# P times V with v as the stationary operand, rows normalised where P is split, and units ordered by query tile

## The chip, the core and the metric

The kernel runs on one core of a Trainium2 chip, as one program, and the metric is device microseconds of one execution. The program has no collective and no second core, so what the five engines and the DMA queues of this core do is all there is. Before the change the median of three runs is 1249.97 us.

## The reference, cut to what matters

The reference is two transformer layers over x (4 x 256 tokens, width 256) with a context of 4 x 1601 rows. Nearly all of the time goes to the attention of the first layer: 16 query heads in 4 groups that share keys and values, head width 128, keys made of 1601 context rows followed by 256 causal self rows.

```
q = rms_norm(x @ wq) ; k = rms_norm(x @ wk) ; both with rope
k_ctx = rms_norm(ctx @ wk_ctx) ; v_ctx = ctx @ wv_ctx
scores = q . [k_ctx, k] * scale + causal mask
probs  = softmax(scores)
out    = (probs @ [v_ctx, v]) @ wo
```

The rest is a quantised feed-forward, a linear attention, and a mixture of experts; these stand in the "tail" of the program and the change touches only the way into it.

## The kernel before, in words

Work is cut into 16 groups (4 batches x 4 key/value heads), each of 8 units: 4 query heads x 2 query tiles of 128 rows. A unit has a score row block of 128 x 1729 or 128 x 1857 (four PSUM banks, `CHUNKS`; the last bank is 193 columns wide for query tile 0 and 321 for tile 1). Everything that goes into a matmul is split in two float16 parts, high and low, and each product is made of three matmuls: high times high, high times low, low times high (`three`).

Each engine's order is written out by hand, with semaphores between engines. In the loop over units, step u does the following.

- TensorE (PE): the first job of the step, the scores of unit u+2 (`qk`, LAG = 2), the other jobs of the step, then P times V of unit u (`pv`). Jobs are the projections of the next group's keys, values and queries (`piece`), transposes of keys (`kq`), and the output projection of the group before (`out`). Which job stands in which step is the table `JOBS_AT`. The jobs take turns in three PSUM banks; a job first waits until the job that had its bank three places earlier has been copied out (`wait_bank`).
- VectorE (DVE): the four maxima of the scores of unit u+2 (`chunk_max`), the bias of its exponential (`row_max`), then the low part of P of unit u+1 in two pieces (`p_lo`: 512 columns, then 1024), with low parts of the jobs between and after them.
- ScalarE (ACT): the two exponentials of unit u+1 (`exp`, 1024 columns and the rest), the high part of P's first 1024 columns (`p_hi`), and high parts of jobs.
- GpSimd (POOL): the high part of the rest of P, the low part of its last 193 or 321 columns (`split_last`), and norms and rope for the next group's keys and queries.
- SyncE (SP): DMA transposes of both parts of P (`turn`) and of the queries (`turn_queries`).

P is not normalised when it is split. v has a column of ones at place 128, so P times V gives the row sum as column 129; DVE takes the reciprocal (`out_norm`), ACT scales the 128 x 128 result into `o_s` (`o_scale`), PE turns four heads at a time with float32 transposes (`out_proj` with i below 2, line 1470), ACT and DVE split that in two parts, and a second `out_proj` multiplies by wo (i = 2, 3).

The scores live in one set of four banks, so `qk` of a unit waits for the exponentials of the unit before it (`exp_done`). P times V lives in one bank (`OB`).

Of the kernel before, what the change touches and what calls it, by code (L numbers as in the profile page):

```python
# [28 lines left out]
P = 128  # L29
# [19 lines left out]
PSCALE_LN = 10 * float(np.log(2.0))  # L49
# [15 lines left out]
def piece_lo_at(g):  # L65
# [27 lines left out]
LAST_JOBS_AT = [[("mean", 1), ("out", 0), ("out", 1)], [("out", 2), ("out", 3)], [], [], [], [], [], []]  # L93
# [5 lines left out]
POOL_AT = [["q00", "q01"], [(1,), "q10"], ["q11", (2, 3)], ["k", (4, 5)], [(6, 7), (8, 9)], [], [], [(0,)]]  # L99
# [57 lines left out]
LAG = 2  # L157
HALF = 2 * BANK
# [22 lines left out]
def span(lt):  # L181

    return (lt + 1) * P + CREM

# [10 lines left out]
def build(nc, x, ctxT, wq, wk, wv, wo, wk_ctx, wv_ctx, q_norm, k_norm, w_gateT, w_upT, w_downT,  # L195
# [3 lines left out]
    with ExitStack() as ctx:  # L199
# [87 lines left out]
        v_h = sm("v_h", [P, 2, KT_N, DH + 1], F16)  # L287
# [8 lines left out]
        mr = sm("mr", [P, 1], F32)  # L296
        nb = sm("nb", [P, 2], F32)
        rden = sm("rden", [P, 2], F32)
        o_s = sm("o_s", [P, LT, REP, DH], F32)
# [61 lines left out]
        for hf in range(2):  # L361
# [33 lines left out]
        qk_done, mx_part, mx_all, nb_done, exp_done = (  # L395
            sem(n) for n in ("qk_done", "mx_part", "mx_all", "nb_done", "exp_done"))
        p_hi_made, p_lo_made, pool_hi, pool_lo, pv_done, rd_done, o_done = (
            sem(n) for n in ("p_hi_made", "p_lo_made", "pool_hi", "pool_lo", "pv_done", "rd_done", "o_done"))
        turned_hi, turned_lo = ([sem(f"{n}{i}") for i in range(2)] for n in ("turned_hi", "turned_lo"))
        ot_tr, ot_hi, ot_lo, oj_mm, x1_done = (sem(n) for n in ("ot_tr", "ot_hi", "ot_lo", "oj_mm", "x1_done"))  # L400
# [161 lines left out]
        def target(job, g):  # L562

            if job[0] == "out":
                return g - 1
            return g + 2 if job == ("piece", 0) else g + 1

        def runs(job, g):

            if job[0] == "out":  # L570
                return g > 0
            return target(job, g) < NG
# [15 lines left out]
        def bank_user(job, g):  # L588
# [6 lines left out]
            if g == NG - 1:  # L595
                return last_user(XBS[i % LT]) if i < LT else (("out", i - LT), g - 1)
            return user_from(g * len(RING) + RING.index(job) - len(XBS))

        def unit_no(g, u):
            return g * UNITS + u  # L600

# [20 lines left out]
        def wait_bank(pe, job, g):  # L622
# [10 lines left out]
            elif i >= LT:  # L633
                pe.wait_ge(x1_done, g * LT + i - LT + 1)
            else:
                pe.wait_ge(ot_lo, g * 2 + i + 1)
# [555 lines left out]
        def _(sp):  # L1192
# [53 lines left out]
            def turn(g, u):  # L1246

                n, slot = unit_no(g, u), u % 2
                w = CT + u % LT + 1
# [5 lines left out]
                sp.wait_ge(pool_lo, n + 1)  # L1255
# [8 lines left out]
            def group(g, last=False):  # L1264
                for u in range(UNITS):
                    turn(g, u)
                    if u in (3, 5) and not last:
                        turn_queries(u // 2 - 1, g + 1)
# [67 lines left out]
        def _(pe):  # L1336
# [127 lines left out]
            def out_proj(i, g, bank):  # L1464

                kv = g % KVH
                if i < LT:
                    pe.wait_ge(o_done, (g + 1) * UNITS - LT + i + 1)
                    for h in range(REP):
                        last = pe.transpose(PS[:, bank, h * P:(h + 1) * P], o_s[:, i, h, :], ident[:, :])  # L1470
                    last.then_inc(ot_tr, 1)
                    return
                lt = i - LT
                if g == 0:
                    pe.wait_ge(pw_lo, KVH)
                pe.wait_ge(ot_lo, g * LT + lt + 1)
# [6 lines left out]
            def qk(g, u, c, par):  # L1483

                h, lt, n_u = u // LT, u % LT, unit_no(g, u)
# [4 lines left out]
                if u < LT and c == 0:  # L1490
                    pe.wait_ge(turned_q[u], 32 * (g + 1))
# [10 lines left out]
            def pv(g, u, par):  # L1502

                n, slot, tiles = unit_no(g, u), u % 2, value_tiles(u % LT)
# [767 lines left out]
```

## Time and profile before

| | |
|---|---|
| median of 3 runs (lowest, highest) | 1249.97 us (1246.26, 1252.24) |
| profiled execution, from first to last instruction | 1249.8 us |
| PE busy | 1150.7 us, 92% |
| DVE busy | 1013.1 us, 81% |
| ACT busy | 816.0 us, 65% |
| POOL busy | 823.1 us, 66% |
| chain that ended last | PE 70%, DVE 12%, ACT 6%, POOL 5%, DMA 3% |

The page gives the profiled execution's span alone, which is 0.2 us under the median of the runs; sums are made against the span. The 16 groups run from about 130 to 1056 us, and the tail after that. An engine's busy share is an average over stages: the last group has almost no jobs, and other limits than the groups ahead of it. A matmul's printed length is modelled and longer than the time until the next one starts, so the distance from start to start, or the chain of work, gives what a matmul costs in a full queue.

### The profile page before, as it was taken

The numbers are of one execution on the slowest core, as the hardware profiler recorded it, in microseconds if no ns is written. First come the engines' busy times: TensorE is split into PE (matmuls) and PEld (weight loads), VectorE is DVE, ScalarE is ACT, GpSimd is POOL, SyncE is SP. The second block draws the span as 40 slices with busy tenths as digits, with TensorE's granted clock in tenths as the row PEclk, the third lists the DMA queues.
The fourth block names the chain that finished last, engine by engine and source line by source line (L and its number), as shares of the span: only waits on it lengthen the run. The fifth ranks groups of instructions, "written<-read, shape, count | busy, mean of one in ns | idle before, by whom it ended". The sixth has DMA issues, their size and how long they took to land.

```text
span 1249.8 us, 30134 instructions
## 1 busy us (share of the span) xinstructions
PE 1150.7 (92%) x11339; PEld 884.5 (71%) x11339; DVE 1013.1 (81%) x1950; ACT 816.0 (65%) x1897; POOL 823.1 (66%) x1004
## 2 busy tenths in 40 slices
PE   4988799999999999999999999999999987568898
PEld 3976477777778777777777787777777766336556
DVE  6676788988888888888888988889888887996752
ACT  4665577777767777777767677777777644347441
POOL 4884587786869596877869596868768632761132
PEclk9989899999999999999999999999999998789899
DMA  9990579778897778798788888777877999141043
GB/s 264 285 207 26 119 143 175 155 157 169 180 179 158 163 148 154 164 193 169 152 167 143 170 152 166 147 158 156 154 155 155 188 189 252 37 78 25 1 85 85
DMA packets 603889, 188.19 MB, mean 151 GB/s; under 512 B 581312, under 2 KB 596816, under 8 KB 603488
## 3 DMA queue, kind: packets, MB, share of 16 engines
q1 hardware_dynamic: 602720, 182.85, 71.1%
q0 software_dynamic: 1024, 3.42, 0.9%
q8 instruction: 90, 1.47, 0.5%
q14 instruction: 55, 0.45, 0.1%
HBM read 32.72 MB, written 8.26 MB: 33 GB/s over the span
## 4 chain that ended last, share of the span: by engine, by line
PE 70%; DVE 12%; ACT 6%; POOL 5%; DMA 3%; SPq 2%; issue 2%; ACTq 0%; POOLq 0%; DVEq 0%
PE PS L1342 15%; PE PS L1344 14%; PE PS L1343 14%; PE PS L1514 7%; PE PS L1510 6%; PE PS L1511 6%; DVE mx L1903 2%; DMA pT_l<-pl 2%; DVE pl L1923 2%; SPq L1203 1%; ACT pr L1688 1%; PE PS L1461 1%; PE PS L1470 1%; DMA rows_of_l<-ctx 1%; DVE wo_l L968 1%
## 5 line engine op out<-in xcount | busy, mean ns | idle before, releaser
L1903 DVE TENSOR_REDUCE mx<-PS 128x1 f32<-128x512 f32 (+2 forms) x512 | 295.9, 621 | 107.7 <-PE PS L1344 106.3
L1510 PE MATMUL PS<-v_h,pT_h 128*128 128x129 f16 (+1 forms) x1856 | 225.0, 221 | 2.0 <-DMA pT_h<-ph 1.3
L1511 PE MATMUL PS<-v_l,pT_h 128*128 128x128 f16 (+1 forms) x1856 | 224.9, 220 | 0.0
L2156 POOL CAST ph<-pr_end 128x705 f16<-128x705 f32 (+1 forms) x128 | 108.2, 846 | 164.3 <-ACT pr_end L1688 164.2
L1342 PE MATMUL PS<-kT_h,qT_h 128*128 128x512 f16 (+2 forms) x512 | 181.5, 355 | 15.9 <-ACT pr L1688 15.9
L1688 ACT ACTIVATE pr<-PS,nb 128x1024 f32<-128x1024 f32 x128 | 144.5, 1129 | 65.4 <-DVE nb L1911 65.4
L1510 PEld LDWEIGHTS PS<-v_h,pT_h 128*128 128x128 f16 (+1 forms) x1856 | 182.3, 98 | 6.0 <-DMA pT_h<-ph 2.9
L1511 PEld LDWEIGHTS PS<-v_l,pT_h 128*128 128x128 f16 (+1 forms) x1856 | 182.5, 98 | 2.5
L1344 PE MATMUL PS<-kT_h,qT_l 128*128 128x512 f16 (+2 forms) x512 | 180.6, 353 | 0.0
L1343 PE MATMUL PS<-kT_l,qT_h 128*128 128x512 f16 (+2 forms) x512 | 180.5, 353 | 0.0
L1923 DVE TENSOR_TENSOR pl<-pr,ph 128x1024 f16<-128x1024 f32 x128 | 174.9, 1366 | 0.0
L1658 ACT ACTIVATE sq<-PS 128x128 bf16<-128x128 f32 (+1 forms) x368 | 99.2, 284 | 111.7 <-PE PS L1344 111.4
L1514 PE MATMUL PS<-v_h,pT_l 128*128 128x129 f16 (+1 forms) x1856 | 130.4, 221 | 8.6 <-DMA pT_l<-pl 8.3
L1592 ACT ACTIVATE ph<-pr 128x1024 f16<-128x1024 f32 x128 | 137.3, 1072 | 0.0
L1514 PEld LDWEIGHTS PS<-v_h,pT_l 128*128 128x128 f16 (+1 forms) x1856 | 113.6, 98 | 10.1 <-DMA pT_l<-pl 9.9
L1688 ACT ACTIVATE pr_end<-PS,nb 128x705 f32<-128x705 f32 (+1 forms) x128 | 118.1, 923 | 3.7 <-DVE pl L1923 3.7
L1342 PE MATMUL PS<-wc_h,ctx 128*128 128x256 f16 (+1 forms) x416 | 113.7, 273 | 1.6 <-DVE v_l L1885 1.6
L1343 PE MATMUL PS<-wc_l,ctx 128*128 128x256 f16 (+1 forms) x416 | 113.6, 273 | 0.0
L1344 PE MATMUL PS<-wc_h,ctx 128*128 128x256 f16 (+1 forms) x416 | 113.6, 273 | 0.0
L1923 DVE TENSOR_TENSOR pl<-pr_end,ph 128x512 f16<-128x512 f32 x128 | 111.5, 871 | 0.7 <-issue 0.6
L2159 POOL TENSOR_TENSOR pl<-pr_end,ph 128x193 f16<-128x193 f32 (+1 forms) x128 | 96.4, 753 | 20.2 <-DMA pT_l<-pl 1.3
L2129 POOL TENSOR_TENSOR rs<-rs,mhalf 128x4 f32<-128x4 f32 (+1 forms) x97 | 101.2, 1043 | 7.6
(291 smaller groups left out, 2848.8 us busy)
## 6 DMA issues: line engine op xcount, KB each, us to landing
stage<-in_ctxT SPq DMA_DIRECT2D x8, 800.5 KB, 8.1
weights_kept<-relay SPq DMA_DIRECT2D x30, 128.0 KB, 2.2
ctx_kept<-ctx SPq DMA_DIRECT2D x4, 800.5 KB, 10.7
ctx<-ctx_kept SPq DMA_DIRECT2D x8, 400.2 KB, 4.1
relay<-in_w_lanes SPq DMA_DIRECT2D x14, 204.9 KB, 3.6
stage<-in_wq SPq DMA_DIRECT2D x4, 512.0 KB, 4.6
relay<-in_wo SPq DMA_DIRECT2D x4, 512.0 KB, 4.2
pT_h<-ph SPq DMA_TRANSPOSE x128, 3.9
```

Of the source, the lines that this page charges most:

```text
L1342: mm(o, ah, bh, start=start, stop=False)
L1343: mm(o, ah, bl, start=False, stop=False)
L1344: return mm(o, al, bh, start=False, stop=stop)
L1510: mm(PS[:, OB, 0:DH + 1], pT_h[0:rows, slot, t, :], v_h[0:rows, par, v, :], start=t == 0, stop=False)
L1511: mm(PS[:, OB, 0:DH], pT_h[0:rows, slot, t, :], v_l[0:rows, par, v, :], start=False, stop=False)
L1514: last = mm(PS[:, OB, 0:DH + 1], pT_l[0:rows, slot, t, :], v_h[0:rows, par, v, :], start=False, stop=t == len(tiles) - 1)
L1592: copy = lambda o, i, scale=1.0: act.activation(o, i, ACT.Copy, scale=scale)
L1688: act.activation(o, i, ACT.Exp, bias=nb[:, slot:slot + 1], scale=SCALE).then_inc(exp_done, 1)
L1903: dve.reduce_max(mx[:, c:c + 1], PS[:, c, 0:cols(u % LT, c)], AX_X).then_inc(mx_part, 1)
L1923: dve.tensor_tensor(pl[:, slot, at], src, ph[:, slot, at], ALU.subtract).then_inc(p_lo_made, 1)
L2129: last = pool.tensor_tensor(rs[:, 0:n], rs[:, 0:n], mhalf[:, 0:n], ALU.pow)
L2156: pool.tensor_copy(ph[:, slot, HALF:LAST + w], pr_end[:, 0:BANK + w]).then_inc(pool_hi, 1)
```

## The change: what it does

1. P times V is computed transposed. v is the stationary operand and the transposed P the moving one, so the result comes out with the head width on the partitions. The column of ones goes, every matmul of `pv` is 128 columns wide, and the float32 transposes on PE (`out_proj` with i below 2) and `o_s` go with it.
2. The row sums now come from the exponentials (`accum_out`), two sums for each unit. DVE adds them and takes the reciprocal (`row_factor`), and the high and low parts of P are made already normalised: `p_hi` and POOL's `split_last` take the factor, so both wait for `rd_done` and no longer only for an exponential.
3. Two units share the bank `OB`, side by side. After the second of a pair, ACT makes the high part (`attended_hi`) and DVE the low part (`attended_lo`) of 256 columns. `pv` of the next even unit waits until the pair before it has its low part (`ot_lo`).
4. POOL no longer makes a low part of P; DVE's `p_lo` takes 705 or 833 columns as its first piece. POOL makes the low part of the queries instead (`q_lo_part`), and SP turns the queries one step later (after units 4 and 6, was 3 and 5).
5. Units are ordered by query tile (`tile_of`): heads 0 to 3 of tile 0, then of tile 1; before, the tiles alternated.
6. `row_max` is one instruction (the scale is folded into the norm weights), and in DVE's step both pieces of `p_lo` stand ahead of all jobs; before, a job stood between them.
7. `JOBS_AT` has two output jobs where it had four, at other places.

```diff
-JOBS_AT = [[("out", 0), ("out", 1), ("piece", 1)],
-           [("piece", 2), ("piece", 3), ("piece", 4)],
+JOBS_AT = [[("piece", 1), ("piece", 2)],
+           [("piece", 3), ("piece", 4)],
            [("piece", 5), ("q", 0), ("piece", 6)],
-           [("piece", 7), ("piece", 8)],
+           [("piece", 7), ("piece", 8), ("out", 1)],
            [("kq", 5), ("piece", 9), ("kq", 4), ("q", 1)],
            [("kq", 1), ("kq", 2), ("kq", 3)],
-           [("out", 2), ("out", 3)],
+           [("out", 0)],
            [("piece", 0)]]
...
+def tile_of(u):
+    return u // REP
...
+        def pair_before(g, u):
+            return -1 if u % 2 else pair_no(g, u // 2 - 1)
...
             def pv(g, u, par):
-                n, slot, tiles = unit_no(g, u), u % 2, value_tiles(u % LT)
+                n, slot, tiles = unit_no(g, u), u % 2, value_tiles(tile_of(u))
                 pe.wait_ge(turned_hi[slot], 16 * (n // 2) + 16)
...
-                wait(pe, o_done, n)
+                if u % 2 == 0:
+                    wait(pe, ot_lo, n // 2)
+                o = PS[:, OB, slot * P:(slot + 1) * P]
                 for t, (v, rows) in enumerate(tiles):
-                    mm(PS[:, OB, 0:DH + 1], pT_h[0:rows, slot, t, :], v_h[0:rows, par, v, :], start=t == 0, stop=False)
-                    mm(PS[:, OB, 0:DH], pT_h[0:rows, slot, t, :], v_l[0:rows, par, v, :], start=False, stop=False)
+                    mm(o, v_h[0:rows, par, v, :], pT_h[0:rows, slot, t, :], start=t == 0, stop=False)
+                    mm(o, v_l[0:rows, par, v, :], pT_h[0:rows, slot, t, :], start=False, stop=False)
...
-                act.activation(o, i, ACT.Exp, bias=nb[:, slot:slot + 1], scale=SCALE).then_inc(exp_done, 1)
+                act.activation(o, i, ACT.Exp, bias=nb[:, slot:slot + 1], scale=1.0,
+                               accum_out=dsum[:, slot, half:half + 1]).then_inc(exp_done, 1)
...
             def p_hi(g, u):
                 n, slot = unit_no(g, u), u % 2
-                act.wait_ge(exp_done, 2 * n + 1)
+                act.wait_ge(rd_done, n + 1)
...
+            def row_factor(g, u):
+                n, slot = unit_no(g, u), u % 2
+                dve.wait_ge(exp_done, 2 * n + 2)
+                factor = rden[:, slot:slot + 1]
+                link(dve.tensor_scalar(factor, dsum[:, slot, 0:1], dsum[:, slot, 1:2], 1 / PSCALE, ALU.add, ALU.mult))
+                dve.reciprocal(factor, factor).then_inc(rd_done, 1)
...
-            def unit(g, u, next_g, next_u, ahead, job):
+            def unit(g, u, next_g, next_u, ahead, between, job):
                 if ahead:
                     for c in range(CHUNKS):
                         chunk_max(next_g, next_u, c)
                     row_max(next_g, next_u)
+                between()
                 p_lo(g, u, 1)
+                p_lo(g, u, 0)
                 job()
-                p_lo(g, u, 0)
                 job()
...
-                pool.tensor_copy(ph[:, slot, HALF:LAST + w], pr_end[:, 0:BANK + w]).then_inc(pool_hi, 1)
-                wait(pool, turned_lo[slot], 16 * (n // 2))
-                pool.wait_ge(pool_hi, n + 1)
-                pool.tensor_tensor(pl[:, slot, at], pr_end[:, BANK:BANK + w], ph[:, slot, at], ALU.subtract)\
-                    .then_inc(pool_lo, 1)
+                pool.tensor_scalar(ph[:, slot, HALF:LAST + w], pr_end[:, 0:BANK + w], factor, 1.0, ALU.mult, ALU.mult)\
+                    .then_inc(pool_hi, 1)
```

`between` is `attended_lo` in even steps and nothing in odd ones; in DVE's step `row_factor(u + 2)` stands after all jobs.

PE, step 6 of a steady group: the end of the scores of the next group's first unit, and what follows it. A row names the line, the operation, the output and the moving and stationary operands, and the semaphores waited for. Before:

```order
L1342 MATMUL PS<-kT_h,qT_h 128x193 [waits kq_lo]
L1343 MATMUL PS<-kT_l,qT_h 128x193
L1344 MATMUL PS<-kT_h,qT_l 128x193
L1499 MATMUL PS<-mask,identb 128x128
L1342 MATMUL PS<-wo_h,oT_h 128x256 [waits ot_lo,kq_lo]
```

Now, at the same place:

```order
L1351 MATMUL PS<-kT_h,qT_h 128x193 [waits kq_lo]
L1352 MATMUL PS<-kT_l,qT_h 128x193
L1353 MATMUL PS<-kT_h,qT_l 128x193
L1501 MATMUL PS<-mask,identb 128x128
L1514 MATMUL PS<-pT_h,v_h 128x128 [waits ot_lo,turned_hi0]
L1515 MATMUL PS<-pT_h,v_l 128x128
```

Before, 12 matmuls of the output projection stood between the mask and `pv` of unit 6; now `pv` follows the mask at once, and it waits for `ot_lo`. In steps 0, 2 and 4 one `piece` (12 matmuls) still stands between.

DVE, steps 5 and 6 of a steady group. Before:

```order
L1903 TENSOR_REDUCE mx<-PS 128x1 [waits qk_done] x4
L1909 TENSOR_REDUCE mr<-mx 128x1 [waits mx_part]
L1911 TENSOR_SCALAR nb<-mr 128x1 [waits mx_all]
L1923 TENSOR_TENSOR pl<-pr_end,ph 128x512 [waits turned_lo0,pool_hi]
L1897 SCALAR_TENSOR_TENSOR kT_l<-PS,wcol,kT_h 128x512 [waits kq_hi]
L1923 TENSOR_TENSOR pl<-pr,ph 128x1024 [waits p_hi_made]
L1897 SCALAR_TENSOR_TENSOR kT_l<-PS,wcol,kT_h 128x512 [waits kq_hi] x2
L1939 SCALAR_TENSOR_TENSOR relay<-relay 128x512 [waits pw_hi]
L1944 RECIPROCAL rden<-PS 128x1 [waits pv_done]
```

Now:

```order
L1896 TENSOR_REDUCE mx<-PS 128x1 [waits qk_done] x4
L1902 TENSOR_REDUCE nb<-mx 128x1 [waits mx_part]
L1922 SCALAR_TENSOR_TENSOR pl<-pr_end,rden,ph 128x833 [waits turned_lo0,pool_hi]
L1922 SCALAR_TENSOR_TENSOR pl<-pr,rden,ph 128x1024 [waits p_hi_made]
L1890 SCALAR_TENSOR_TENSOR kT_l<-PS,wcol,kT_h 128x512 [waits kq_hi] x3
L1909 TENSOR_SCALAR rden<-dsum 128x1 [waits exp_done]
L1910 RECIPROCAL rden<-rden 128x1 [waits dve_step]
L1939 SCALAR_TENSOR_TENSOR relay<-relay 128x512 [waits pw_hi]
L1896 TENSOR_REDUCE mx<-PS 128x1 [waits qk_done] x4
L1902 TENSOR_REDUCE nb<-mx 128x1 [waits mx_part]
L1946 SCALAR_TENSOR_TENSOR oT_l<-PS,oT_h 128x256 [waits ot_hi]
```

The first low part of a key transpose (`kT_l`) moved behind both pieces of `p_lo`, `row_factor` waits for the exponentials at the end of the step, and `attended_lo` (`oT_l`) of step 6 stands behind the maxima of the scores that PE made just ahead of its `pv`.

## Rows read from the trace of the kernel before

**Rows 1.** The page, part 1: busy us (share of the span) and instructions.

```profile
PE 1150.7 (92%) x11339; PEld 884.5 (71%) x11339; DVE 1013.1 (81%) x1950; ACT 816.0 (65%) x1897; POOL 823.1 (66%) x1004
```

**Rows 2.** Busy time by stretch, a steady one: length, PE, PEld, DVE, ACT, POOL, clock, DMA.

```profile
304.00:368.00 64.00, 63.48 (x680) 49.38 (x678) 53.84 (x103) 46.08 (x119) 45.49 (x58) 1.00 0.97 189
```

**Rows 3.** Waits of 300 to 1000 us: us in total, times, longest.

```profile
DVE mx L1903 <- PE PS L1344: 82.9, 63, 1.8
...
PE PS L1342 <- ACT pr L1688: 7.7, 12, 0.7
```

**Rows 4.** Chain that ended last, 480 to 560 us: start, us, what.

```profile
484.44 0.44 PE PS L1470 x4
...
513.55 0.88 PE PS L1514 x15
...
520.75 1.01 ACT pr L1688
...
541.44 0.44 PE PS L1470 x4
```

**Rows 5.** PE in order of time, steps 5 and 6: start, us, instruction.

```profile
524.17 0.22 PE L1499 MATMUL PS<-mask,identb 128*128 128x128 bf16 x1
524.23 1.04 PE L1461 MATMUL PS<-ident,kr 128*128 128x128 f32 x8
...
527.69 0.27 PE L1342 MATMUL PS<-wo_h,oT_h 128*128 128x256 f16 x1
527.80 0.27 PE L1343 MATMUL PS<-wo_l,oT_h 128*128 128x256 f16 x1
```

**Rows 6.** DVE in order of time over the same steps.

```profile
522.67 2.38 DVE L1903 TENSOR_REDUCE mx<-PS 128x1 f32<-128x512 f32 x4 [0.86 <-PE PS L1344]
525.09 0.16 DVE L1909 TENSOR_REDUCE mr<-mx 128x1 f32<-128x4 f32 x1
525.28 0.15 DVE L1911 TENSOR_SCALAR nb<-mr 128x1 f32<-128x1 f32 x1
525.36 0.69 DVE L1923 TENSOR_TENSOR pl<-pr_end,ph 128x512 f16<-128x512 f32 x1
525.97 0.75 DVE L1897 SCALAR_TENSOR_TENSOR kT_l<-PS,wcol,kT_h 128x512 f16<-128x512 f32 x1
526.63 1.22 DVE L1923 TENSOR_TENSOR pl<-pr,ph 128x1024 f16<-128x1024 f32 x1
527.76 1.41 DVE L1897 SCALAR_TENSOR_TENSOR kT_l<-PS,wcol,kT_h 128x512 f16<-128x512 f32 x2
529.08 0.68 DVE L1939 SCALAR_TENSOR_TENSOR relay<-relay 128x512 f16<-128x512 f32 x1
```

**Rows 7.** Groups by form, DVE, 300 to 1000 us: count, busy us, mean ns, idle before.

```profile
L1923 DVE TENSOR_TENSOR pl<-pr,ph 128x1024 f16<-128x1024 f32 x98 | 134.5, 1373 | 0.0
L1923 DVE TENSOR_TENSOR pl<-pr_end,ph 128x512 f16<-128x512 f32 x98 | 86.1, 879 | 0.0
L1885 DVE SCALAR_TENSOR_TENSOR v_l<-PS,v_h 128x256 f16<-128x256 f32 x84 | 34.5, 410 | 0.0
```

**Rows 8.** The same view, POOL.

```profile
L2156 POOL CAST ph<-pr_end 128x833 f16<-128x833 f32 x50 | 44.1, 882 | 58.3 <-ACT pr_end L1688 58.3
...
L2159 POOL TENSOR_TENSOR pl<-pr_end,ph 128x193 f16<-128x193 f32 x49 | 27.3, 557 | 7.4 <-POOL ph L2156 0.4
```

**Rows 9.** The same view, ACT: what an accumulated sum adds behind an activation.

```profile
L1658 ACT ACTIVATION_READ_ACCUMULATOR sq<-PS 128x1 f32 x264 | 56.5, 215 | 0.0
```

**Rows 10.** Chain that ended last, 1050 to 1066 us, the way into the tail.

```profile
1050.17 0.85 PE PS L1470 x4
...
1057.00 0.71 DVE qi L1055
...
1060.57 0.14 issue
...
1062.64 0.67 DVE tern L1977
```

**Rows 11.** Busy time by stretch, in the last group; columns as in Rows 2.

```profile
1008.00:1040.00 32.00, 26.12 (x286) 19.13 (x283) 29.84 (x57) 13.72 (x18) 10.39 (x11) 1.00 0.84 156
```

More of the change, by code:

```diff
@@ L90 @@
 PREP_JOBS = [("piece", 0)] + [j for j in JOB_LIST if j[0] != "out"]
-LAST_JOBS_AT = [[("mean", 1), ("out", 0), ("out", 1)], [("out", 2), ("out", 3)], [], [], [], [], [], []]
+LAST_JOBS_AT = [[("mean", 1)], [], [], [("out", 1)], [], [], [("out", 0)], []]
 TERNARY_AT = {1: 0, 2: 1, 3: 2}
@@ L570, in runs @@
             if job[0] == "out":
-                return g > 0
+                return g >= job[1]
             return target(job, g) < NG
@@ L1266, in group @@
                     turn(g, u)
-                    if u in (3, 5) and not last:
-                        turn_queries(u // 2 - 1, g + 1)
+                    if u in (4, 6) and not last:
+                        turn_queries(u // 2 - 2, g + 1)
                     if g == 0 and u == 1:
@@ L1464, in out_proj @@
             def out_proj(i, g, bank):
[L1466 to L1473, printed above, removed]
+                kv, lt = g % KVH, i
                 if g == 0:
                     pe.wait_ge(pw_lo, KVH)
-                pe.wait_ge(ot_lo, g * LT + lt + 1)
+                pe.wait_ge(ot_lo, pair_no(g, PAIRS // LT * (lt + 1)))
                 for h in range(REP):
@@ L1583, in _ @@
             turn_first(0, 1)
-            for i, before in ((1, (("out", 3), NG - 2)), (2, (("out", 0), NG - 1)), (3, (("out", 1), NG - 1))):
-                wait_bank(pe, *before)
-                out_proj(i, NG - 1, job_bank(("out", i), NG))
+            wait_bank(pe, ("out", 1), NG - 2)
+            out_proj(1, NG - 1, job_bank(("out", 1), NG))
             tail()
@@ L1712, in weight_piece_hi @@
                 copy(piece_h, piece_f, WS).then_inc(pw_hi, 1)
-            kinds = {"out": out_hi_part, "piece": piece_out, "kq": kq_hi_part, "q": q_hi_part,
+            kinds = {"out": lambda i, g, bank: None, "piece": piece_out, "kq": kq_hi_part, "q": q_hi_part,
                      "mean": lambda i: None}
@@ L1870, in _ @@
             dve.memset(ss[:, :], 1.0)
-            for par in range(2):
-                dve.memset(v_h[:, par, :, DH:DH + 1], 1.0)
+            dve.tensor_scalar(wcol[:, :], wcol[:, :], float(np.sqrt(SCALE)), None, ALU.mult)
             for lt in range(LT):
                 for t in (ph, pl):
-                    last = dve.memset(t[:, lt, LAST + span(lt):(CT + lt + 1) * P], 0.0)
+                    last = dve.memset(t[:, :, LAST + span(lt):(CT + lt + 1) * P], 0.0)
             last.then_inc(made_const, 1)
@@ L1999, in job, with out_before @@
                         if todo:
-                            run_job(g, todo.pop(0), kinds)
+                            run_job(g, todo.pop(0), kinds | {"q": lambda lt, g, par, bank: None})
+                    def out_before():
+                        if pair_before(g, u) >= 0:
+                            attended_lo(pair_before(g, u))
                     if u + LAG < UNITS:
-                        unit(g, u + 1, g, u + LAG, True, job)
+                        unit(g, u + 1, g, u + LAG, True, out_before, job)
                     elif u + 1 < UNITS:
-                        unit(g, u + 1, g + 1, 0, not last, job)
+                        unit(g, u + 1, g + 1, 0, not last, out_before, job)
                     elif not last:
-                        unit(g + 1, 0, g + 1, 1, True, job)
+                        unit(g + 1, 0, g + 1, 1, True, out_before, job)
+                    else:
+                        out_before()
                     if u == lane_at(g) and not last:
@@ L2011, in group @@
                         job()
+                    if u + LAG < UNITS or not last:
+                        row_factor(*((g, u + LAG) if u + LAG < UNITS else (g + 1, u + LAG - UNITS)))
                     if first and u in (0, 2):
@@ L2075, in _ @@
             row_max(0, 0)
-            unit(0, 0, 0, 1, True, lambda: None)
+            row_factor(0, 0)
+            unit(0, 0, 0, 1, True, lambda: None, lambda: None)
+            row_factor(0, 1)
             groups(dve, group)
-            for i in range(1, 2 * LT):
-                out_lo_part(i, NG - 1, job_bank(("out", i), NG))
+            attended_lo(pair_no(NG, 0) - 1)
+            out_add(1, NG - 1, job_bank(("out", 1), NG))
             tail()
```

144 lines of the change are left out of this document (69 added, 75 removed).

## The prediction

> **What bounds the kernel now.** I read the busy shares first, then a steady stretch, the waits, the chain that ended last, and only then single stretches in order of time. The shares name TensorE with 92% of the span [rows 1], and in a steady stretch it is busy 63.48 of 64.00 us while VectorE is busy 53.84, ScalarE 46.08 and GpSimd 45.49, all at a granted clock of 1.00 [rows 2]. Since a matmul's printed length is modelled, I take its cost from the chain: a group returns after 541.44 - 484.44 = 57.0 us, and the P times V matmuls of 129 columns cost 0.88 / 15 = 58.7 ns each [rows 4]. The waits of TensorE have one large entry, the scores behind an exponential, 7.7 us in 12 groups, or 0.64 a group, with the longest 0.7 [rows 3]; the chain passes through it at 520.75 in step 5 [rows 4]. So a steady group is TensorE's work plus one short wait, and any new wait of TensorE adds its whole length. The last group differs: VectorE is busy 29.84 of 32 us and TensorE 26.12 [rows 11].
>
> **What the change takes off TensorE, for each of 15 groups.** (A) Two times four float32 transposes go: 0.44 for four [rows 4], so -0.88. (B) The ones column goes. Units of query tile 0 have 14 key tiles and those of tile 1 have 15, so a group has 4 x 14 + 4 x 15 = 116, with two matmuls of 129 columns each, 232 in all. From below one column costs its share, 58.7 / 129 = 0.46 ns, 0.11 a group; from above a matmul falls to 56 ns (an estimate: about 0.11 for 256 columns by the two starts at 527.69 and 527.80 [rows 5], halved), 232 x 2.7 ns = 0.63. I take half of the upper end, -0.31. A and B give -1.19 a group, or -17.9 us.
>
> **(C) The new wait of even `pv`.** `attended_lo` is queued on VectorE behind the maxima of the scores that TensorE made just before. The order shows it for step 6, and no job stands between the mask and `pv` there now. The trace has the time: the mask matmul starts at 524.17 [rows 5], VectorE's last `mr` begins at 525.09 [rows 6], 0.92 later. The new single reduction writes `nb` in its place; some 0.08 later `attended_lo` starts, 0.41 long (the `v_l` of 256 columns out of PSUM, same kind and size [rows 7]), and 0.14 goes by until TensorE issues, the hand-over that the chain shows as issue [rows 10]. So `pv` starts 0.92 + 0.08 + 0.41 + 0.14 = 1.55 after the mask, where the next matmul now starts 0.06 after it (524.17 to 524.23 [rows 5]). Step 6 costs 1.49. In steps 0 and 2 one `piece` lies between, 12 matmuls of 256 columns, each 0.11 by the two starts at 527.69 and 527.80 [rows 5], so 1.31 of cover and 0.18 left each. Step 4 has a `piece` and a key transpose, and I leave 0.12 for a VectorE that comes a little late. Sum: 1.49 + 0.18 + 0.18 + 0.12 = +1.97. Bounds: 1.49 (jobs cover the other three) to 2.6 (VectorE is 0.2 late at each of the four). Behind the waiting `pv` stand the next step's job and scores, and behind these all engines.
>
> **(D) The first output job of step 6.** It takes a bank of the ring that waits for a key transpose's low part. That `kT_l` now stands behind both pieces of `p_lo`. Before: the 512-column piece starts at 525.36, `kT_l` at 525.97, the 1024-column piece at 526.63 and the next `kT_l` at 527.76 [rows 6], so from start to start 0.61, 0.66 and 1.13. Now `kT_l` starts after 833 columns (0.61 for 512, plus 321 at 1.02 ns, an estimate from 1.22 for 1024 less 0.69 for 512 [rows 6], makes 0.94) and 1024 (1.13): 525.09 + 0.08 + 0.94 + 1.13 + 0.75 for `kT_l` + 0.14 = 528.13. TensorE would come there at 527.65, 0.04 ahead of 527.69 [rows 5]. That is a wait of 0.48. VectorE also begins late: `row_factor` of unit 6 waits for the second exponential and its sum. The first starts at 520.75 and takes 1.01 [rows 4]; 833 columns more take 0.82 and two accumulator reads 0.215 each [rows 9], which gives 523.0, and with 0.14 and two short instructions of 0.15 [rows 6] 523.4, where the maxima used to start at 522.67. Part of the 0.8 is idle time anyway (0.86 ahead of the four maxima [rows 6]); I take 0.4, so D = +0.9, between 0 (the ring's bank is free earlier) and 1.4.
>
> **(E) The old wait on the exponential.** Each exponential is followed by an accumulator read of 0.215 [rows 9], which makes the 0.64 worse; the stop of TensorE in step 4 lets ScalarE catch up. I take +0.1, between -0.64 (the wait is gone) and +0.5.
>
> **Costed at nothing, with the cover.** GpSimd's low part of the queries takes the place of its low part of P (0.557 for 193 columns, eight times a group [rows 8]), and GpSimd is idle 18.5 of 64 us [rows 2]; the queries are read two steps after they are turned. SP turns the queries after units 4 and 6, and the transposes of P of units 5 and 7 are then issued behind that; GpSimd makes the low parts in steps 3 and 5 with the spare time just named, and if it were late those transposes and `pv` behind them would be late by as much. GpSimd's `tensor_scalar` of 833 columns is not in the trace: below, the copy of the same size, 0.88; above, the subtraction's rate of 557 / 193 = 2.9 ns a column, 2.4 us [rows 8]. It has one tensor input like the copy, so I take about 1.1; without that cover `p_lo` comes late (second rival). ScalarE's `p_hi` now waits for the factor, about 0.4 late, with ScalarE idle 28% of the stretch [rows 2]; without it the transposes of P would arrive late for `pv`. VectorE's longer first piece (+0.33 a unit) stands against two `kT`-sized query parts, `nb`'s second step and GpSimd's contention that go.
>
> **Sum.** -0.88 - 0.31 + 1.97 + 0.9 + 0.1 = +1.78 a group, times 15 = +26.7. In the last group VectorE is the bound: +0.5 a unit (0.33 of columns and two short instructions less one) for seven units, 3.5, less the two oT_l of 512 columns, 1.25, is +2.2. The way into the tail loses the four transposes of 0.85 at 1050.17 and I take half of the 4.9 us from the end of `qi` at 1057.00 + 0.71 to `tern` at 1062.64, since low parts of two jobs and two copies no longer stand there [rows 10]: -0.85 - 2.5 = -3.3. So 1249.8 + 26.7 + 2.2 - 3.3 = 1275.4, I say **1275 us**. The profiled span is 0.2 under the median, so nothing is added.
>
> **The rivals.** *First, the new wait takes the place of the old one (not slower).* While TensorE stands at `pv`, VectorE and ScalarE go on, the 0.64 of step 5 disappears, and the ring's bank is free in time. For it: all other engines have 10 to 18 us to spare in the stretch [rows 2]. Against it: the wait for `ot_lo` begins after the old one in the same group, and what comes between is VectorE's own queue. The sum is then -1.19 + 1.49 (up to 1.97) - 0.64 = -0.34 to +0.14 a group, -5 to +2 us, and less 1.1 at the end: 1244 to 1251. It decides if the waits of TensorE, old and new together, stay below 0.64 + 1.19 = 1.83 us a group. Were step 6 covered as well, it would be 1249.8 - 17.9 - 1.1 = 1231. *Second, VectorE and GpSimd hold each other up (slower still).* GpSimd's high part takes 2.4 us instead of 1.1, `p_lo` starts 0.7 to 1.3 late, and D grows by as much: +10 to +20 us, 1285 to 1295, more if each unit's `p_lo` delays `pv`. For it: the 512-column piece takes 0.69 in the stretch above [rows 6] but 0.879 in the mean [rows 7], the 1024-column piece 1.22 and 1.373. Against it: VectorE no longer meets GpSimd's eight subtractions, and the wait for `pool_hi` keeps `p_lo` off that unit's own split. The Trainium skill, "SBUF — State Buffer", section "SBUF: two separate sides", says that a VectorE instruction with two SBUF inputs and a GpSimd instruction that reads SBUF exclude each other for the whole instruction; the trace's means above the undisturbed lengths agree with such collisions, and by that rule a `p_lo` that meets the 2.4 us split would lose all of it. *Third, D does not arise:* 1249.8 + 15 x 0.88 - 1.1 = 1262, the lower edge of my own case.
>
> **How the numbers follow.** My case, 1262 to 1288 (D between 0 and 1.4 with C near 1.97, and its centre 1275), has 0.60; the second rival, 1285 to 1310, 0.15; something between no change and my case, 1256 to 1262, 0.05; the first rival 0.20, of which 0.12 ends within 0.5% (6.2 us, about what a measurement of this kernel can tell from no change) and 0.08 below that. Leaving out the half of the first rival under 1250 and the half of the second over 1290 gives 1250 to 1290, with under 2 in 10 outside. Slower: 0.60 + 0.15 + 0.05 = 0.80.
>
> **What would show it.** The period of a group should be near 58.8 us. Right for C: TensorE idle in front of `pv` (line 1514) once a group for about 1.5 us behind VectorE's `oT_l`, and three short ones. Right for D: an output job's first matmul idle 0.5 to 1.4 behind `kT_l`. Right for A and B: no transposes of `o_s`, and `pv` at 56 ns a matmul. The forecast is wrong if the wait for `ot_lo` in step 6 is under 0.5, if the exponentials' wait goes, or if GpSimd's `tensor_scalar` lasts over 2 us.

## The result, and the profile after

The changed kernel takes 1273.31 us (median of 4 runs, 1272.64 to 1274.03) against 1248.62 of the kernel before beside it: a ratio of 1.0184, with a 95% interval of 1.0155 to 1.0212. The forecast was 1275 us. That the number came so close is in part luck: by the stages below the 15 groups lost 5.5 us less than forecast and the last group 5.4 more, and within a group a wait that was missed and one that went nearly cancel.

The page of the changed kernel gives busy us (share of the span) and instructions:

```profile
PE 1134.9 (89%) x11211; PEld 859.8 (68%) x11211; DVE 1061.6 (84%) x1951; ACT 825.0 (65%) x2057; POOL 808.1 (64%) x907
```

TensorE has 15.8 us less to do than in [rows 1] and takes longer: it went from 92% to 89%. A steady stretch and one of the last group (length, then PE, PEld, DVE, ACT, POOL, clock, DMA):

```profile
304.00:368.00 64.00, 59.36 (x646) 45.88 (x644) 56.55 (x103) 44.47 (x121) 42.21 (x49) 1.00 0.98 176
1008.00:1040.00 32.00, 23.69 (x247) 17.05 (x245) 25.06 (x50) 14.90 (x26) 7.80 (x11) 0.89 1.05 209
```

In the steady stretch TensorE lost 4.1 us of busy time against [rows 2] and VectorE gained 2.7. In the last group, nobody is full any more [rows 11]. TensorE's waits between 300 and 1000 us, all but one of 0.7 (us in total, times, longest):

```profile
PE PS L1514 <- DVE oT_l L1946: 16.3, 12, 1.4
PE PS L1351 <- DVE kT_l L1890: 7.4, 12, 0.7
PE PS L1470 <- DVE kT_l L1892: 6.5, 12, 0.5
```

Where there was one entry of 7.7 us behind the exponential [rows 3] there are three, 1.36, 0.62 and 0.54 a group, and the old one is gone. These lengths count from the modelled end of the matmul ahead; from start to start, less that matmul's own step, they are some 0.16 longer. TensorE in order of time in steps 5 and 6 shows all three:

```profile
528.10 0.66 PE L1470 MATMUL PS<-ident,kr 128*128 128x128 f32 x4 [0.54 <-DVE kT_l L1892]
...
535.46 0.28 PE L1351 MATMUL PS<-wo_h,oT_h 128*128 128x256 f16 x1 [0.65 <-DVE kT_l L1890]
...
538.98 0.22 PE L1501 MATMUL PS<-mask,identb 128*128 128x128 bf16 x1
540.56 0.22 PE L1514 MATMUL PS<-pT_h,v_h 128*128 128x128 f16 x1 [1.35 <-DVE oT_l L1946]
```

`pv` of unit 6 starts 540.56 - 538.98 = 1.58 after the mask instead of 0.06. The chain that ended last leaves TensorE altogether here (start, us, what):

```profile
526.64 0.52 ACT qn_h L1592
527.16 0.52 ACT relay L1592
527.68 1.09 ACT pr L1687 x2
...
529.74 0.23 DVE rden L1909
530.16 2.19 DVE mx L1896 x4
...
540.00 0.42 DVE oT_l L1946
```

The exponential of unit 6 stands behind two copies of ScalarE, the factor behind the exponential, and from there VectorE works for 10.7 us without a gap (maxima, both pieces of `p_lo`, three low parts of keys, its own copy of the weights, maxima again) until the low part for which `pv` of unit 6 waits.

Two profiled spans are compared by stages, with the starts of the mask matmuls of the first unit, of the last group's first unit and of the last unit as their borders. Before the change they start at 133.39, 988.52 and 1036.91. Of the changed kernel:

```profile
129.70 0.22 PE L1501 MATMUL PS<-mask,identb 128*128 128x128 bf16 x1
1006.04 0.22 PE L1501 MATMUL PS<-mask,identb 128*128 128x128 bf16 x1
1062.06 0.22 PE L1501 MATMUL PS<-mask,identb 128*128 128x128 bf16 x1
```

| stage | before | changed | difference | forecast |
|---|---|---|---|---|
| ahead of the first mask | 133.4 | 129.7 | -3.7 | 0 |
| 15 groups | 855.1 | 876.3 | +21.2 | +26.7 |
| last group, 7 steps | 48.4 | 56.0 | +7.6 | +2.2 |
| from there to the end | 212.9 | 209.0 | -3.8 | -3.3 |

The first line is no effect of the change: among the experiments below kernels whose code ahead of the first mask is that of the changed one reached it between 129.0 and 135.2 us, and the one whose code there is that of the kernel before at 128.2. Without that line the profiles differ by 25.0, the medians by 24.7. The last line is safer in its sign than in its size: experiments with the changed code there took 208.8 to 212.0 us, the one with the code before 213.5.

### The profile page after: what moved, and what is told of

Its sections match the earlier page's. It is cut to its first block, busy times and chain, and to the rows that moved or that the text cites. A ratio compares the mean times of both kernels' runs of the same rounds, so it can differ in the third digit from the quotient of the medians.

```text
span 1271.1 us, 29495 instructions
## 1 busy us (share of the span) xinstructions
PE 1134.9 (89%) x11211; PEld 859.8 (68%) x11211; DVE 1061.6 (84%) x1951; ACT 825.0 (65%) x2057; POOL 808.1 (64%) x907
## 3 DMA queue, kind: packets, MB, share of 16 engines
q0 software_dynamic: 1024, 3.42, 0.9%
## 4 chain that ended last, share of the span: by engine, by line
PE 59%; DVE 22%; ACT 7%; POOL 4%; issue 3%; SPq 3%; DMA 2%; ACTq 0%; POOLq 0%; DVEq 0%
PE PS L1351 12%; PE PS L1353 12%; PE PS L1352 12%; DVE mx L1896 7%; PE PS L1514 6%; PE PS L1518 6%; PE PS L1515 5%; DVE pl L1922 3%; DVE kT_l L1890 2%; SPq L1213 2%; ACT pr L1687 1%; ACT pr_end L1687 1%; DVE wo_l L978 1%; DMA rows_of_l<-ctx 1%; DVE oT_l L1946 1%
## 5 line engine op out<-in xcount | busy, mean ns | idle before, releaser
L2166 POOL TENSOR_SCALAR ph<-pr_end,rden 128x705 f16<-128x705 f32 (+1 forms) x128 | 125.5, 981 | 229.1 <-DVE rden L1910 224.2
L1514 PE MATMUL PS<-pT_h,v_h 128*128 128x128 f16 (+1 forms) x1856 | 223.0, 220 | 33.3 <-DVE oT_l L1946 32.4
L1515 PE MATMUL PS<-pT_h,v_l 128*128 128x128 f16 (+1 forms) x1856 | 223.2, 220 | 0.0
L1514 PEld LDWEIGHTS PS<-pT_h,v_h 128*128 128x128 f16 (+1 forms) x1856 | 181.8, 98 | 46.2 <-issue 44.0
L1592 ACT ACTIVATE ph<-pr,rden 128x1024 f16<-128x1024 f32 x128 | 146.9, 1147 | 90.1 <-DVE rden L1910 90.1
L1922 DVE SCALAR_TENSOR_TENSOR pl<-pr,rden,ph 128x1024 f16<-128x1024 f32 x128 | 203.4, 1589 | 0.0
L1515 PEld LDWEIGHTS PS<-pT_h,v_l 128*128 128x128 f16 (+1 forms) x1856 | 182.5, 98 | 0.5
L1922 DVE SCALAR_TENSOR_TENSOR pl<-pr_end,rden,ph 128x705 f16<-128x705 f32 (+1 forms) x128 | 148.3, 1159 | 0.0
L1518 PE MATMUL PS<-pT_l,v_h 128*128 128x128 f16 (+1 forms) x1856 | 126.4, 220 | 3.6 <-DMA pT_l<-pl 3.6
L1518 PEld LDWEIGHTS PS<-pT_l,v_h 128*128 128x128 f16 (+1 forms) x1856 | 110.3, 98 | 4.0 <-DMA pT_l<-pl 3.9
```

The costliest lines, as they stand in the source:

```text
L1514: mm(o, v_h[0:rows, par, v, :], pT_h[0:rows, slot, t, :], start=t == 0, stop=False)
L1515: mm(o, v_l[0:rows, par, v, :], pT_h[0:rows, slot, t, :], start=False, stop=False)
L1518: last = mm(o, v_h[0:rows, par, v, :], pT_l[0:rows, slot, t, :], start=False, stop=t == len(tiles) - 1)
L1592: copy = lambda o, i, scale=1.0: act.activation(o, i, ACT.Copy, scale=scale)
L1922: dve.scalar_tensor_tensor(pl[:, slot, at], src, rden[:, slot:slot + 1], ph[:, slot, at], ALU.mult, ALU.subtract).then_inc(p_lo_made, 1)
L2166: pool.tensor_scalar(ph[:, slot, HALF:LAST + w], pr_end[:, 0:BANK + w], factor, 1.0, ALU.mult, ALU.mult)\
```

## The experiments

Two theories were set against each other. **Theory 1** is the prediction's: each wait of TensorE is a cost of its own, so taking one away gives its length back. **Theory 2**: the chain above, from ScalarE's copies to `attended_lo`, is one run that bounds steps 5 and 6, TensorE's waits there are shares of one delay, and taking one away makes the next longer. Times are medians; ratios are against the kernel before on the same chip.

**The low part ahead of the maxima.**

```diff
             def unit(g, u, next_g, next_u, ahead, between, job):
+                between()
                 if ahead:
                     for c in range(CHUNKS):
                         chunk_max(next_g, next_u, c)
                     row_max(next_g, next_u)
-                between()
```

> Only VectorE's order changes: the low part of a pair's result (attended_lo) is taken ahead of the four maxima and no longer behind them. Theory 1 (each wait of TensorE is a cost of its own, as in the sum): the waits in front of even P times V go, 1.91 us in each of 15 groups (28.7) and most of the 11 us that they take in the last group, so about 1236 us, with the waits of jobs behind a key transpose's low part as before (1.48 a group). Theory 2 (VectorE's unbroken run through steps 5 and 6 is the bound, and TensorE's waits are shares of one delay): the wait for attended_lo goes, but what TensorE wins comes back in front of jobs and scores, under half of it stays, 1255 us or more.

1255.01 us, ratio 1.0043 (1.0024 to 1.0061): 18.3 us less than the changed kernel. TensorE's waits in the same stretch:

```profile
PE PS L1351 <- DVE kT_l L1890: 7.7, 12, 0.6
PE PS L1518 <- DMA pT_l<-pl: 7.3, 4, 5.2
...
PE PS L1351 <- ACT pr L1687: 1.8, 4, 1.0
```

The whole wait for `oT_l` is gone. The 15 groups take 855.1 us, 21.2 less than in the changed kernel, where theory 1 had 28.7: the waits behind `kT_l` stay, and others come up behind the exponential and behind the transposes of P. So the place of `attended_lo` cost as much as the 15 groups lost in all; what theory 1 gets wrong is the size of what is given back. The last group gave back 2.4 us where theory 1 had most of 11. Theory 2 had 1255 or more, with under half of the gain left: the time fits, but by the 15 groups 21.2 of 28.7 are left.

**A job between the two pieces of the low part of P.**

```diff
                 p_lo(g, u, 1)
-                p_lo(g, u, 0)
                 job()
+                p_lo(g, u, 0)
                 job()
```

> Only VectorE's order changes: a job stands between the two pieces of the low part of P again, so a key transpose's low part comes some 1.2 us earlier. Theory 1: the two waits of TensorE behind kT_l go (0.70 in front of the key transpose of step 5, 0.78 in front of the output job of step 6), and the old wait on the exponential (0.84) may come back: 1273 less 15 x 1.48 is 1251 if it stays away, 1264 if it comes back whole. Theory 2: VectorE's run does not get shorter, so attended_lo of step 6 ends when it did, the wait in front of P times V grows by what the other two lose, and the time stays at 1270 to 1275 us.

1279.34 us, ratio 1.0239 (1.0223 to 1.0254), slower than the changed kernel by 6.0, which neither theory said.

```profile
PE PS L1514 <- DVE oT_l L1946: 23.6, 12, 2.0
PE PS L1351 <- ACT pr L1687: 8.7, 11, 1.5
```

Both waits behind `kT_l` went, 1.16 a group. The wait for `oT_l` grew from 1.36 to 1.97 and the one on the exponential came back with 0.73. What was won in front of the jobs is lost at the next two places: theory 2 in kind.

**Both edits together.** 

> Both edits: attended_lo ahead of the maxima, and a job between the two pieces of the low part of P. Theory 1: 1236 less 22 is 1214 us, or 1227 if the old wait on the exponential comes back. Theory 2: no better than the first edit alone by more than 5 us.

1262.11 us, ratio 1.0092 (1.0067 to 1.0116), 7.1 worse than the first edit alone.

```profile
PE PS L1514 <- DMA pT_h<-ph: 11.8, 12, 2.6
PE PS L1351 <- ACT pr L1687: 11.1, 12, 1.6
```

Here the transposes of P pay: `pT_h` of a unit is issued on SP's queue behind `pT_l` of the unit before, and the later second piece of `p_lo` makes `pT_l` late. This is read from the order and from SP's queue, which waits 2.0 us a time for `pl` here and 1.7 in the first edit; no run tests it.

**The output job behind the scores, on TensorE.**

```diff
-                    job()
+                    if last or u != UNITS - LAG:
+                        job()
                     if ahead:
                         for c in range(CHUNKS):
                             qk(*at, c, ap)
```

> Only TensorE's order changes: the output job of step 6 stands behind the scores of the next group's first unit instead of ahead of them, so its 12 matmuls (1.31 us) lie between the mask and P times V of unit 6. Theory 1: the job covers the wait for attended_lo, which falls from 1.52 to 0.21, so 15 x 1.31 = 20 us less, 1253 us. Theory 2: VectorE takes up the maxima of these scores no earlier than now, because it works without a break from the row factor of unit 6 on; attended_lo ends when it did and nothing is won, 1270 to 1275 us.

1270.45 us, ratio 1.0154 (1.0127 to 1.0180).

```profile
PE PS L1514 <- DVE oT_l L1947: 12.8, 12, 1.1
PE PS L1351 <- ACT pr_end L1688: 7.9, 12, 0.7
```

The cover of 1.31 us took only 0.29 a group off the wait for `oT_l`, and the scores now wait 0.66 where the output job waited 0.62. The view puts that down to the exponential of unit 7; the first scores also wait for the same low part of the keys. That is theory 2's forecast. A job that covers a wait on VectorE helps only if VectorE has a gap to use the time, and here it has none.

**The weight copies late (a failed edit).** The next weights' high part on ScalarE goes from the end of step 4 to step 6, their low part on VectorE from step 5 to step 7.

```diff
 def piece_hi_at(g):
-    return 4 if g else 6
+    return 6
 def piece_lo_at(g):
-    return 5 if g else 6
+    return 7 if g else 6
```

> The changed kernel with the next weights' high part moved on ScalarE from the end of step 4 to the end of step 6, and their low part on VectorE from step 5 to step 7 (0.52 and 0.59 us a group). Nothing else moves. Theory 1 (each wait of TensorE a cost of its own): neither copy stands in front of a wait of the sum, 1273 us. Theory 2 (the run ScalarE's work at the end of step 4, exponential of unit 6, row factor, VectorE without a break until attended_lo of step 6): the run becomes 0.52 + 0.59 = 1.1 shorter; the output job comes some 0.5 earlier, and then attended_lo is bound by the mask (1.49 behind it), so about 0.5 a group is won: 1264 to 1268 us.

1322.49 us, ratio 1.0569 (1.0529 to 1.0608). The waits of SP's queue say why; it is a queue that both theories forgot:

```profile
SPq L1291 <- DVE relay L1939: 74.0, 11, 7.3
```

The store of these weights stands on SP's queue in step 7. It waited 74.0 / 11 = 6.7 us a group for the copy, with the next units' transposes of P behind it, and TensorE waited 29.9 us in 11 places for `pT_h`:

```profile
PE PS L1514 <- DMA pT_h<-ph: 29.9, 11, 4.0
```

Two kernels with the same fault went along. 

> The same two copies moved, and attended_lo ahead of the maxima. In the kernel with attended_lo ahead alone TensorE still waits 0.80 in front of the output job, 0.40 on the exponential and 0.51 in front of the key transpose of step 5. Theory 2: the first two stand behind the exponential of unit 6 and shrink by up to 0.52 and 0.40, so 0.5 to 0.9 a group, 1241 to 1248 us. Theory 1: the copies matter to none of them, 1255 us.

1289.24 us, ratio 1.0306 (1.0280 to 1.0331). 

> As the kernel with attended_lo ahead of the maxima and the two weight copies late, and ScalarE's high part of the second queries (0.52 us) also leaves the end of step 4 for step 5. Theory 2: another 0.5 off the run in front of the exponential of unit 6, but the key transpose of step 5 (0.51) waits for VectorE's low part of P and stays, so 0 to 0.4 a group more than without it, 1236 to 1246 us. Theory 1: 1255 us.

1285.48 us, ratio 1.0273 (1.0239 to 1.0308). Neither decides anything on its question.

**The copies in step 6**, so that the store finds them ready (`piece_hi_at` and `piece_lo_at` return 6 in every group).

> The changed kernel with both copies of the next weights at the end of step 6 (before: ScalarE's at the end of step 4, VectorE's in step 5). The run that had VectorE's copy in step 7 held up SP's queue, where the next units' transposes wait behind the store of these weights (6.7 us a group); here the copy is ready when that store is due. Theory 1 (each wait of TensorE a cost of its own): 1273 us. Theory 2 (one run from ScalarE's work at the end of step 4 to attended_lo of step 6): the output job's wait falls by about 0.5 a group, the wait for attended_lo stays near 1.5 behind the mask, 1264 to 1268 us.

1269.63 us, ratio 1.0157 (1.0128 to 1.0187), 3.7 below the changed kernel, between what the two theories had. The waits, and VectorE's maxima in step 6:

```profile
PE PS L1514 <- DVE oT_l L1946: 16.3, 12, 1.4
...
PE PS L1351 <- DVE kT_l L1890: 5.0, 12, 0.6
```

```profile
535.07 2.26 DVE L1896 TENSOR_REDUCE mx<-PS 128x1 f32<-128x512 f32 x4 [0.60 <-PE PS L1353]
```

VectorE now waits 0.60 for these scores, where it had no gap in the changed kernel, and the wait for `oT_l` is 16.3 us as before, to the digit. So that wait has a floor of its own, the way from the mask over the last maximum to `oT_l`, which the prediction had priced; the run of VectorE is a second limit that ended at the same time. The output job's wait fell by 0.2 a group, not by the 0.5 of theory 2. Theory 1's price is right, and theory 2 is right that it can't be won on TensorE's side or by an earlier job alone.

**Both pieces first, alone, in the kernel before.**

```diff
                 p_lo(g, u, 1)
-                job()
                 p_lo(g, u, 0)
                 job()
+                job()
```

> One part of the change alone, in the kernel before: VectorE makes both pieces of the low part of P ahead of all jobs of a step. Theory 1: the jobs' waits behind kT_l appear here too, up to 0.7 in step 5 and 0.3 in step 6 a group, beside the old 0.84 on the exponential, 1255 to 1265 us. Theory 2: a stop in front of the key transpose of step 5 takes the place of the wait on the exponential behind it in the same step, 1247 to 1254 us.

1257.78 us, ratio 1.0062 (1.0038 to 1.0086).

```profile
PE PS L1342 <- ACT pr L1688: 7.7, 12, 0.7
PE PS L1342 <- DVE kT_l L1897: 3.4, 11, 0.3
```

The wait behind `kT_l` appears in front of the output job and stands beside the old wait on the exponential, which keeps its 7.7 us of [rows 3]: as theory 1 has it. In front of the first key transpose of step 5 nothing waits here.

**The last group's ternary steps behind even steps.**

```diff
-TERNARY_AT = {1: 0, 2: 1, 3: 2}
+TERNARY_AT = {2: 0, 4: 1, 6: 2}
```

> The changed kernel, and only the last group differs: VectorE's three ternary steps (2.4 us each) stand behind steps 2, 4 and 6, where no wait of P times V follows, and no longer behind 1, 2 and 3. If the last group was mis-sized because attended_lo stands behind a ternary step and the maxima in two of its steps (waits of 3.9 and 4.3 us), these two fall to some 1.5 and the time to 1266 to 1269 us. If the last group is bound by VectorE's total work, as the prediction had it, nothing changes: 1273 us.

1270.12 us, ratio 1.0155 (1.0139 to 1.0171), 3.2 below the changed kernel; TensorE from 1000 to 1060 us, first the changed kernel, then this one:

```profile
PE PS L1514 <- DVE oT_l L1946: 11.0, 4, 4.3
```

```profile
PE PS L1514 <- DVE oT_l L1946: 5.9, 4, 1.8
```

The longest wait falls from 4.3 to 1.8, and the last group's seven steps from 56.0 to 46.0 us. Of these 10 us the median shows 3.2, a little less than the 4 to 7 that were expected; by its profile the third ternary step now stands 10.8 behind the last mask, in the tail, which took 2.3 longer, and this kernel reached the first mask 5.5 later, at the upper end of the scatter named above. Why that stage differs from kernel to kernel stays open.

**Three edits together**: `attended_lo` ahead of the maxima, copies in step 6, ternary steps behind even steps. 

> Three edits together: attended_lo ahead of the maxima, both weight copies at the end of step 6, the last group's ternary steps behind steps 2, 4 and 6. From the kernel with attended_lo ahead alone (1255): 0.4 to 0.9 a group less in front of the output job and of the scores of unit 7 (6 to 13 us), and the last group 3 to 7 us less, so 1236 to 1246 us. If the waits only move on to the transposes of P, 1250 us or more.

1243.06 us, ratio 0.9939 (0.9914 to 0.9964), faster than both kernels.

**A job between the pieces in step 4 alone, and ScalarE's second query copy one step later**, on top of these three.

```diff
-           [("kq", 5), ("piece", 9), ("kq", 4), ("q", 1)],
-           [("kq", 1), ("kq", 2), ("kq", 3)],
+           [("kq", 5), ("piece", 9), ("kq", 4)],
+           [("kq", 1), ("kq", 2), ("kq", 3), ("q", 1)],
...
                 p_lo(g, u, 1)
+                if u == 5:
+                    job()
                 p_lo(g, u, 0)
```

> The kernel of the three edits (1243) with two more: in step 4 alone a job (the last key block's low part) stands between the two pieces of the low part of P, so the key transpose of step 5 no longer waits behind a 1024-column piece of 2.06 us; and ScalarE's high part of the second queries moves from the end of step 4 to step 5, so that the exponential of unit 6 does not come to bind in its place. The kernel of three edits waits 0.51 a group in front of that transpose and 0.13 on the exponential. If the first goes and the second does not grow, 15 x 0.5 = 8 us less, 1235 us; if the exponential takes its place (as it did where a job stood between the pieces in every step), 1241 to 1245 us; slower if the transposes of P come late for it.

1234.24 us, ratio 0.9883 (0.9862 to 0.9904).

```profile
304.00:368.00 64.00, 63.75 (x688) 49.08 (x686) 59.73 (x109) 48.85 (x136) 47.00 (x52) 1.00 1.04 189
```

```profile
PE PS L1351 <- DVE kT_l L1890: 5.0, 11, 0.6
PE PS L1518 <- DMA pT_l<-pl: 4.9, 6, 2.8
PE PS L1514 <- DMA pT_h<-ph: 2.9, 5, 1.7
```

The wait in front of the key transpose is gone and the one on the exponential has not come back. TensorE is busy 63.75 of 64.00 us again, with the lighter work of the changed kernel, and the 15 groups take 838.2 us (133.27 to 971.45 by the masks), 16.9 less than before. In groups 4 to 13 a group takes 55.80 us, 1.40 less than before the change. TensorE's waits, from start to start, come to 0.97 a group here and 1.02 before, so nearly all of it is the 1.34 by which TensorE's work fell. That gain was there in the changed kernel too; the order of the copies on VectorE and ScalarE had hidden it.

## Why the prediction was right, and where it was not

**A and B, right, B a little small.** No transposes of `o_s` are left (two times 0.44), and the last pass of `pv` takes 0.84 for 15 matmuls in the chain, 56 ns each, where [rows 4] had 58.7. By the starts of the matmuls TensorE's work fell by 1.37 a group, forecast 1.19: the transposes are 0.88 of it, and the ones column 0.48, nearer to the upper end of 0.63 than the half that was taken.

**C, right.** The wait of step 6 is 1.58 - 0.06 = 1.52, forecast 1.49. In steps 0 and 2 a `piece` covers most, as these starts show:

```profile
553.91 0.27 PE L1353 MATMUL PS<-wsf_h,xT_l 128*128 128x256 f16 x1
554.23 0.22 PE L1514 MATMUL PS<-pT_h,v_h 128*128 128x128 f16 x1
```

554.23 - 553.91 - 0.11 = 0.21, forecast 0.18; in step 2 it is 0.18. In step 4 it is too short for the view of waits, and the starts show it:

```profile
524.70 0.22 PE L1462 MATMUL PS<-ident,kr 65*128 65x65 f32 x1
524.88 0.22 PE L1514 MATMUL PS<-pT_h,v_h 128*128 128x128 f16 x1
```

That is 0.18, where the same step is 0.06 in the first experiment, so 0.12, as forecast. The sum is 2.03, forecast 1.97 (the expectations above leave step 4 out and say 1.91). That the wait is the place of `attended_lo` is shown by the first experiment, and that its length is the way behind the mask by the copies in step 6, which left it unchanged.

**D, right at its place, and one wait missed.** The output job of step 6 waits 0.62 by the view of waits, 0.78 from start to start, forecast 0.9. But the same bank ring holds the first key transpose of step 5 behind the low part of the last key block, which also moved behind `p_lo`: 0.54 (0.70). The prediction costed that move for one of the two jobs that follow it. In the kernel before with the same order nothing waits there. The trace says what differs: VectorE and GpSimd in step 4.

```profile
525.64 2.06 DVE L1922 SCALAR_TENSOR_TENSOR pl<-pr,rden,ph 128x1024 f16<-128x1024 f32 x1
527.63 0.41 DVE L1892 TENSOR_TENSOR kT_l<-PS,kT_h 128x256 f16<-128x256 f32 x1
...
533.46 1.28 DVE L1922 SCALAR_TENSOR_TENSOR pl<-pr,rden,ph 128x1024 f16<-128x1024 f32 x1
```

```profile
525.21 1.42 POOL L2145 TENSOR_TENSOR kr<-kr,rs 128x512 f32<-128x512 f32 x1
...
529.00 1.04 POOL L2145 TENSOR_TENSOR kr<-kr,rs 128x512 f32<-128x512 f32 x1
```

The 1024-column piece takes 2.06 where GpSimd's product of 512 columns lies beside it and 1.28 in step 5; the product itself takes 1.42 there and 1.04 alone. The Trainium skill, "SBUF — State Buffer", section "SBUF: two separate sides", says that a VectorE instruction with two SBUF inputs and a GpSimd instruction that reads SBUF exclude each other for a whole instruction; these two lengths agree with it. The experiments shift the one against the other. In the last experiment, with a job between the pieces in step 4, the two lie like this:

```profile
512.65 1.11 POOL L2147 TENSOR_TENSOR kr<-kr,rs 128x512 f32<-128x512 f32 x1
513.12 1.73 DVE L1922 SCALAR_TENSOR_TENSOR pl<-pr,rden,ph 128x1024 f16<-128x1024 f32 x1
```

The piece starts 0.43 behind the product in the changed kernel, 0.47 here and 0.12 in the first experiment; its length is 2.06, 1.73 and 2.06, and in each it ends 1.08 behind the product's end. Of the 95 such pieces between 300 and 1000 us in the changed kernel, the 23 that meet no GpSimd instruction take 1.28. So the piece waits for the product, and the 0.78 that this costs is more than the whole wait of 0.70; `attended_lo` and the longer first piece ahead of it add some 0.4; with `attended_lo` moved, in the first experiment, 0.52 of the wait is left.

**E, wrong.** The step of the prediction that failed is "I take +0.1": the old wait on the exponential did not grow, it went, about -1.0 a group from start to start (0.84 for itself, the rest two small waits). That the exponentials' wait goes is one of the signs by which the prediction itself would be wrong. The first rival had that mechanism, but with the stop of `pv` as what takes its place, and with TensorE's waits together below 1.83 us a group; they are 3.60. It is the missed stop in front of the key transpose: in step 5 TensorE resumes at 528.10, and its transposes last to about 528.6; the first half of the exponential is done at 527.68 + 1.09 = 528.77 in the chain, so in this group 0.23 of the wait is left; in 9 of the 12 groups between 300 and 1000 us the scores follow the transposes without a break. With that stop taken away the wait on the exponential was back, 0.73 a group. So -1.0 stands against +0.8 missed (0.70, and 0.09 that the transposes and scores behind it start late), and the sum of a steady group, forecast +1.78, is -1.37 + 2.03 + 0.78 + 0.79 - 1.02 = +1.21, as measured (58.41 against 57.20 in groups 4 to 13). The first two groups of the kernel before were shorter, 55.8 and 56.4, which makes 1.41 over all 15.

**The last group, mis-sized.** Forecast as VectorE's work, +2.2; measured +7.6. In two of its steps `attended_lo` stood not only behind the maxima but also behind a ternary step, and the wait in front of `pv` was 3.9 and 4.3:

```profile
1037.75 0.27 PE L1514 MATMUL PS<-pT_h,v_h 128*128 128x128 f16 x1 [3.92 <-DVE oT_l L1946]
```

Moving the ternary steps took the last group to 46.0. So the step that failed is "In the last group VectorE is the bound": its work was not the bound, the order was.

**Costed at nothing, mostly right.** GpSimd's longer split takes 1.06 in the mean (forecast 1.1), so the second rival's 2.4 us did not come:

```profile
L2166 POOL TENSOR_SCALAR ph<-pr_end,rden 128x833 f16<-128x833 f32 x48 | 50.7, 1057 | 65.2 <-DVE rden L1910 65.2
```

VectorE's step is longer than its cover allowed, 56.55 against 53.84 of 64 us. What the prediction had no term for is the 1024-column piece, with a mean of 1.615 in place of 1.373 [rows 7], 1.9 us a group; this is the second rival's collision, at another place and without its 2.4 us:

```profile
L1922 DVE SCALAR_TENSOR_TENSOR pl<-pr,rden,ph 128x1024 f16<-128x1024 f32 x96 | 155.0, 1615 | 0.0
```

**The way into the tail, right in its terms.** From the end of `qi` to `tern` it takes 2.5 us where [rows 10] had 4.9, the half that was taken, and the transposes are gone. The stage's -3.8 against a forecast of -3.3 says less, since kernels with the same code there differ by 3 us.

## What to carry to other kernels

A copy that frees a PSUM bank belongs ahead of the work that the engine gets from the matmuls made in the meantime; behind it, the next writer of that bank waits for that work's whole length. Price a reordered queue for every job that follows it, not for the one first found, and for each wait ask what it hides: here one stop in front of a transpose hid another on the exponential. Before moving a copy, read the DMA queue that waits for it.

## What was not expected of the hardware

TensorE's granted clock fell in the changed kernel's last group. A stretch of it, in which TensorE first stood 3.03 us for a transpose of P's low part, and two matmuls behind that wait:

```profile
1017.00:1025.00 8.00, 6.09 (x44) 3.43 (x44) 3.70 (x8) 2.59 (x4) 0.67 (x2) 0.79 1.21 243
```

```profile
1019.92 0.63 PE L1351 MATMUL PS<-kT_h,qT_h 128*128 128x512 f16 x1
1020.35 0.63 PE L1352 MATMUL PS<-kT_l,qT_h 128*128 128x512 f16 x1
```

The 512-column matmuls start 0.43 apart there, twice the 0.22 of the chain in a steady group, which is the 1.2 GHz level. With the ternary steps moved, all six stretches of 10 us from 1000 to 1060 us show 1.00, of which one:

```profile
1020.00:1030.00 10.00, 6.16 (x73) 4.61 (x72) 7.17 (x18) 5.47 (x11) 1.95 (x3) 1.00 1.16 254
```

Behind the wait of 3.92 too, the matmuls of `pv` start 0.11 apart (1037.91 to 1038.02) where 0.056 is usual. So a long wait was paid twice, once as the wait and once in the matmuls behind it.
